# Joint stage: the last batch's output products ahead of the second-to-last unit's quantised products

## What was changed

Only step 7 and the tail behind it change.
- **TensorE**: in step 7 the output products of both image tiles come ahead of unit 6's `turn_q`, and those of the text tile between `turn_q(6)` and `ternary(6)`. The text products go to PSUM bank 4 (`text_out`) and wait for the last `masked` in place of `add(6)`.
- **VectorE**: `split_y(7)` comes ahead of `scale(6)`; `add(6)` moves out of the step, behind the residuals and sums of all three last tiles; `agent_norm_sums(6)` comes behind `split_unit(one)`.
- **ScalarE**: `agent_norm(6)` comes behind `unit_norm(three)` and `round_unit(two)`, and so directly ahead of `scaled_rows(one)`; **GpSimd**: `agent_root(6)` behind `unit_root(three)`.

No operation is added or taken away.

```diff
--- before.py
+++ after.py
@@ -826,6 +826,10 @@
             bank = (0, 1, 4)[u - LAST] if u >= LAST else 2
             return ps[:, bank, :].bitcast(BF16)[:, 0:len(unit(u)) * D]
 
+        def text_out(b):
+
+            return ps[:, 4 if b == LAST else 2, 0:D]
+
         def out_rows(b, t):
 
             return ps[:, 3, 0:D] if b == LAST and t else ps[:, 6, t * D:t * D + D]
@@ -999,9 +1003,12 @@
                 mm.then_inc(wo_done, 1)
 
             def output_text(b):
-                pe.wait_ge(h2_done, b)
+                if b == LAST:
+                    pe.wait_ge(masked, NP * B)
+                else:
+                    pe.wait_ge(h2_done, b)
                 for j in range(NP):
-                    mm = split_products(nc, ps[:, 2, 0:D], y_hi_text[:, j, :], y_lo_text[:, j, :],
+                    mm = split_products(nc, text_out(b), y_hi_text[:, j, :], y_lo_text[:, j, :],
                                         wo_hi[:, j, :], wo_lo[:, j, :], j == 0, j == NP - 1)
                 mm.then_inc(wo_done, 1)
 
@@ -1086,12 +1093,14 @@
                     rotate(u)
                 if is_batch(b + 1):
                     projections(b + 1)
-                elif is_unit(u):
+                if b == LAST:
+                    output(b, 0)
+                    output(b, 1)
                     turn_q(u)
+                    output_text(b)
                     ternary(u)
-                if is_batch(b):
-                    if is_batch(b + 1):
-                        pe.wait_ge(gate_read, 2 * (b + 1) + 1)
+                elif is_batch(b):
+                    pe.wait_ge(gate_read, 2 * (b + 1) + 1)
                     output(b, 0)
                 if b == -1:
                     ffn_weights()
@@ -1099,7 +1108,7 @@
                     denominators(b + 1)
                     scores(b + 1, 0)
                     spread_out(b + 1)
-                if is_batch(b):
+                if is_unit(b):
                     output(b, 1)
                     if ends(b):
                         output_text(b)
@@ -1250,9 +1259,9 @@
             unit_norm(one)
             unit_norm(two)
             round_unit(one)
+            unit_norm(three)
+            round_unit(two)
             agent_norm(LAST - 1)
-            round_unit(two)
-            unit_norm(three)
             scaled_rows(one)
             round_unit(three)
             scaled_rows(two)
@@ -1349,7 +1358,7 @@
             def residual_text(b):
                 dve.wait_ge(wo_done, wo_count(b + 1))
                 r = hres[:, text_tile(b), :]
-                nc.vector.tensor_tensor(r, ps[:, 2, 0:D], r, ALU.add).then_inc(res_done, 1)
+                nc.vector.tensor_tensor(r, text_out(b), r, ALU.add).then_inc(res_done, 1)
 
             def ffn_weights():
                 dve.wait_ge(w_in, 16 * (3 + FC))
@@ -1470,13 +1479,15 @@
                     agent_norm_sums(u - 1)
                 if 1 <= b + 2 < B:
                     rows_split(nc, g, dve, b + 2)
+                if b == LAST:
+                    split_y(b)
                 if is_unit(u):
                     scale(u)
                 if b == -1:
                     ffn_weights()
                 if is_batch(n):
                     phi(n, 0)
-                if is_batch(b):
+                if is_unit(b):
                     split_y(b)
                 if is_batch(n):
                     phi(n, 1)
@@ -1490,7 +1501,7 @@
                     phi(n, 3)
                 if b == 0:
                     ffn_split()
-                if is_unit(u):
+                if is_unit(u) and b < LAST:
                     add(u)
                 if is_batch(n):
                     invert(n)
@@ -1506,10 +1517,11 @@
                 dve.wait_ge(wo_done, wo_count(LAST) + 1 + t)
                 residual_tile(LAST, t).then_inc(res_done, 1)
                 unit_sums(u)
-            agent_norm_sums(LAST - 1)
             residual_text(LAST)
             unit_sums(three)
+            add(LAST - 1)
             split_unit(one)
+            agent_norm_sums(LAST - 1)
             split_unit(two)
             scale(one)
             agents(LAST - 2)
@@ -1586,8 +1598,8 @@
             one, two, three = parts
             unit_root(one)
             unit_root(two)
+            unit_root(three)
             agent_root(LAST - 1)
-            unit_root(three)
             for u in parts:
                 agent_root(u)
 
```

## The computation

```
h = concatenate([tok_mixer(x), txt], axis=1)                    # 8 x 288 x 256

h = h + linear_attention(layernorm(h))                          # 8 heads of 64
    # q, k = elu(x Wq)+1, elu(x Wk)+1;  S, z: running sums decayed by sigmoid(decay_log)
    # y = (q S) / (q z) * sigmoid(x Wg + b);  returns y @ W_O.T

h = h + ffn(layernorm(h))
    # xh = x @ Hadamard;  scale = max|xh| / 7 per row;  q = clip(round(xh/scale), -8, 7)
    # returns (q * scale) @ ternary(weight).T

h = h + agent_attention(layernorm(h))                           # over a whole batch
h = h + mixture_of_experts(layernorm(h))                        # 8 experts, 2 taken, and shared ones
return h
```

## The kernel as it stood

| | |
|---|---|
| median of 3 runs | 694.28 us (693.92, 694.28, 697.61) |
| the profiled execution's own time | 695.29 us |
| its span, first to last instruction | 693.5 us |
| PE busy | 578.4 us, 83% of the span |
| PE weight loads | 460.5 us, 66% |
| DVE busy | 446.0 us, 64% |
| ACT busy | 259.8 us, 37% |
| POOL busy | 212.9 us, 31% |
| mean granted TensorE clock | 0.908 |

### Profiler output for the unedited kernel

The page is one execution under the profiler, slowest core; times in us unless marked ns, Lnnn a source line. Parts: engine busy times, 40 slices in busy tenths (PEclk is TensorE's granted clock), DMA queues, the critical chain, the costliest instruction groups (busy, mean ns, idle before and its releaser), DMA issues. The chain is left out here.

```text
span 693.5 us, 10750 instructions
## 1 busy us (share of the span) xinstructions
PE 578.4 (83%) x3633; PEld 460.5 (66%) x3633; DVE 446.0 (64%) x1062; ACT 259.8 (37%) x545; POOL 212.9 (31%) x291
## 2 busy tenths in 40 slices
PE   4889857789999999988988967652999799999883
PEld 4566535658686768777777755331779699998782
DVE  1388897576877777778887868548768442232156
ACT  1512212335262636354554434500431055555410
POOL 2336455121010111011111112833101377777600
PEclk9999986799999999999999986565899899999997
DMA  6211011100000000000000051401200133333376
GB/s 198 88 46 46 30 61 47 46 1 1 1 1 1 2 1 1 1 1 1 1 1 1 1 172 56 115 0 46 76 17 1 38 99 107 102 106 100 94 226 197
DMA packets 27441, 36.97 MB, mean 53 GB/s; under 512 B 4542, under 2 KB 22783, under 8 KB 27391
## 3 DMA queue, kind: packets, MB, share of 16 engines
q1 hardware_dynamic: 23166, 24.78, 11.7%
q0 software_dynamic: 4224, 11.54, 5.3%
HBM read 25.95 MB, written 10.35 MB: 52 GB/s over the span
## 5 line engine op out<-in xcount | busy, mean ns | idle before, releaser
L611 PE MATMUL ps<-b_x_hi,wa_hi 128*128 128x288 f32 x192 | 59.8, 311 | 7.0 <-DVE w1raw L1307 3.0
L1532 POOL TENSOR_TENSOR c_rstd<-c_ve,mhalf 128x2 f32<-128x2 f32 (+2 forms) x20 | 13.4, 671 | 154.5 <-DVE c_ve L510 154.5
L2460 DVE TENSOR_TENSOR w1raw<-ps,w1raw 128x192 f32<-128x192 f32 x43 | 15.4, 358 | 68.6 <-ACT w1raw L2261 67.0
L612 PE MATMUL ps<-b_x_lo,wa_hi 128*128 128x288 f32 x192 | 58.3, 303 | 0.0
L613 PE MATMUL ps<-b_x_hi,wa_lo 128*128 128x288 f32 x192 | 58.0, 302 | 0.0
L2520 POOL DMA_INDIRECT kv<-x_rows,r_src_i x43 | 41.7, 970 | 28.4 <-DVE r_src_i L2382 11.1
L2147 PE MATMUL ps<-w,w1raw 96*128 x172 | 44.7, 382 | 1.2 <-ACT w1raw L2273 1.2
L1578 POOL TENSOR_TENSOR w1raw<-w1raw 128x288 f32<-128x288 f32 x16 | 15.3, 978 | 97.7 <-DVE w1raw L1307 97.7
L1168 ACT CAST b_y_hi<-b_yt 128x256 fp32r<-128x256 f32 x32 | 12.8, 399 | 86.5 <-DVE b_yt L1289 86.5
L611 PEld LDWEIGHTS ps<-b_x_hi,wa_hi 128*128 128x128 f32 x192 | 37.6, 196 | 10.0 <-DVE w1raw L1307 4.4
L1301 DVE TENSOR_TENSOR w1raw<-ps,decay 128x1024 f32<-128x1024 f32 x32 | 38.6, 1206 | 7.9 <-PE ps L967 7.9
(11 more groups left out here) (380 smaller groups left out, 1614.6 us busy)
## 6 DMA issues: line engine op xcount, KB each, us to landing
d_x_hi<-y_rows SPq DMA_DIRECT2D x18, 256.0 KB, 4.1
w1raw<-in_W_t SPq DMA_DIRECT2D x8, 384.0 KB, 5.9
x_rows<-w1raw SPq DMA_DIRECT2D x6, 384.0 KB, 2.5
a_xt<-in_x_t SPq DMA_DIRECT2D x8, 256.0 KB, 3.4
a_xfl<-in_x_flat SPq DMA_DIRECT2D x8, 256.0 KB, 2.7
out<-hres SPq DMA_DIRECT2D x16, 128.0 KB, 3.7
w<-in_W_t SPq DMA_DIRECT2D x8, 192.0 KB, 4.1
w1raw<-in_Ws_t SPq DMA_DIRECT2D x1, 768.0 KB, 10.5
```

The lines of the kernel that those rows point to most:

```text
L611: nc.tensor.matmul(out, x_hi, w_hi, start=start, stop=False)
L612: nc.tensor.matmul(out, x_hi, w_lo, start=False, stop=False)
```

## Timing with the edit

Run time went down by 0.53%.

Over 20 runs each, the median went from 695.38 to 692.38 us; the ratio is 0.9947 with an interval of 0.9923 to 0.9970, so the change is worth about half a per cent, 2 to 5 us of the 695. The time forecast was 690.9 in a range of 689.8 to 693.3. Of the 1.5 us between forecast and median, 1.1 lie in the base: the forecast was counted from the 694.28 of three runs, and 20 runs of before give 695.38. The rest is 3.4 us of gain forecast against 3.0 between the medians.

What follows compares the result with a forecast made beforehand. The prediction took the end of the joint stage, with TensorE and VectorE waiting on each other, as the bound. Steps gave 3.12 us, overlaps 0.32 more, taken as 3.4: 694.28 to 690.9 us, range 689.8 to 693.3.

Steps and rivals of the forecast that it cites:

- The place at which the gain is read: Start of the turn of tile one's integers on TensorE, 427.07 before, forecast at 423.95 ahead of the overlap correction.
- Each step of VectorE's clock: Predicted VectorE schedule of the joint stage's end, from y_lo at 408.93 to tile one's quantising at 423.31.
- the joints: Four places where an independent instruction starts 0.08 us before the one ahead ends; 0.32 us back, 3.12 to 3.44.
- What is late next: Unit 6's agent norm on ScalarE, at 420.30 for 1.10 us, now ahead of tile one's scaled rows, which could start earlier.
- The cover for the copy: The text tile's 12 products (1.4 us at 2.4 GHz) hide ScalarE's copy, which cost TensorE a 0.68 us pause.
- The clock: TensorE's granted clock may fall in the 1.7 us stop; if back 4.1 us after 408.97, only 0.2 us is lost.
- The first rival: TensorE stays at 1.2 GHz through part or all of the output products: gain only 0.7 to 2.9 us; chance 0.21.
- the near one of its two ends: Clock back 4.1 us after output products start, 0.2 us lost; the other end, low throughout, loses 2.7 of 3.4.
- The second rival: Clock at 2.4 GHz when the last tiles' relay of turns starts: 0.15 to about 0.5 us more gain; chance 0.18.
- Slower: Clock stays low until the agent stage is over; its product groups lose 2.5 us, giving 696.1 us; chance 0.04.
- the same roots in another order: GpSimd's roots, including unit 6's agent root behind tile three's, were only reordered; no extra time was priced.
- would have undone the order: Said of the text products' old wait for add(6), replaced by the last mask; no size given.

Runs made afterwards that it cites:

- e7: After, with unit 6's agent norm on ScalarE moved behind tile one's scaled rows and tile three's rounding; last take to agent stage 27.29 us (after 28.44), time 691.22 us.
- e4: After, with the text tile's output products behind unit 6's quantised products; last take to agent stage 30.15 us (after 28.44), time 692.43 us.
- e5: After, with 12 unread products filling TensorE's pause ahead of the output products; last take to agent stage 28.27 us (after 28.44), time 689.91 us.
- e3: After, with only the rests of y back behind scale(6); last take to agent stage 30.92 us (after 28.44), time 693.15 us.
- e6: After, with the rests of y back behind scale(6) and 20 unread products in TensorE's pause; last take to agent stage 27.93 us, time 693.52 us.
- e1: After, with add(6) back ahead of the three last residuals; last take to agent stage 32.57 us (before 31.81), time 696.16 us.
- e2: After, with TensorE's order as before, unit 6's turn and products first; last take to agent stage 33.61 us (before 31.81), time 694.45 us.
- e8: After, with unit 6's agent work moved behind the last tiles' urgent steps, unit 5's agents and ScalarE reordered; last take to agent stage 26.61 us, time 688.90 us.
- e10: After, unchanged, profiled and run once more; last take to agent stage 28.43 us (first 28.44), time 692.25 us.
- e9: After, with unit 6's add and agent part ahead of the text's residual; last take to agent stage 28.73 us (after 28.44), time 700.47 us (before 702.99).

## Looking back

### Why the prediction was right

- **The place at which the gain is read** held: the turn of tile one's integers came 3.35 earlier, the end of the stage 3.37, against a sum of 3.12 to 3.44 and a forecast of 3.4.
- **Each step of VectorE's clock** lay within 0.25 us (after's times less 1.60): `y_lo` done 408.95 for 408.93, the idle ahead of the quantising 1.09 for 1.1, the residuals at 412.74, 414.01 and 415.39 for 412.80, 414.07 and 415.34, `add(6)` at 416.66 for 416.61, the agent norm at 420.17 for 420.30, tile three's rests at 422.01 for 422.26, tile one's quantising at 423.06 for 423.31. The steps taken to their listed ends run late by the joints that the sum then gave back in one figure. Two slips: 411.04, 408.97 and 423.95 hold 0.04 us of handing over from engine to engine that no row is given for (the trace after has 0.04 to 0.06 at these places), and the lower end of the range, 690.9 less 0.5 and 0.4, is 690.0 and not 689.9.
- **What is late next** was named rightly: e7 took it away and gained 1.0 to 1.15.
- **The cover for the copy**, 0.68, is shown by e4 with 0.67.
- **The clock**: it fell, came back some 3.5 us after the output products began (4.1 was taken), and cost 0.17 (e5; "0.2" in the prediction). The first rival's condition, a low clock under part of the output products, came true in after as well, for about two thirds of the image tiles' products; its price, 0.5 to 2.7 of the 3.4, did not, as VectorE's pace hides the low clock there. It was paid in e3's order. The prediction put that rival at 0.21 by looking at the products alone; that the earlier `y_lo` goes with a shorter time at the low clock, it did not see: it entered the move of the rests as 1.0 us of earlier start against 1.1 of VectorE's idling. e3 and e6 show the start to be worth nothing with the clock held. It took the near one of its two ends because the clock of before had come back 4.1 us after steady products began; in e3 it took 6.0, so that the near end came true is in part luck.
- **The second rival**, a faster relay at 2.4 GHz, did not come: the clock was low there again, and tile three's add waited 0.50 for TensorE, in before 0.15.
- **Slower**: the clock came back with the last agent sums (434.6), as in before (436.7). It fell sooner within the agent stage's first group of four products, which took 1.50 us (at 437.40) in place of 1.23. That is a small part of what this rival had priced, and it does not last: the group of 36 products behind it starts 3.38 earlier than in before, counted from the last `take`. But each half alone has a longer stretch than before (e1, e2), which the prediction did not work out; it only said that the old wait "would have undone the order".
- **Missed**: the prediction has GpSimd do "the same roots in another order". One of them took 1.1 us longer (below); it cost nothing, as ScalarE used it 4.6 us after it was done.

On the total, 0.53% by the ratio lies just over half a per cent, as the forecast of 3.4 lay just under 3.47: the runs can't tell which side is right, the stretch says 3.37. Nor does the time by itself choose the forecast: the median of 692.38 lies closer to the first rival's 692.5 than to 690.9. It is the ratio to before (2 to 5 us, over that rival's middle of 1.8), the stretch, and the 0.17 of e5 that do.

### What to carry to other kernels

When one engine's products are pulled ahead of another unit's, the consumer's order has to be turned with them, or the first wait just moves: replay both lists together, and look for the cover that a moved step gives to a chain on other engines. Price an earlier start of TensorE not only in time but also by the pause that it shortens and by the clock behind it, and see whether the next engine paces the products anyway, for then the clock hardly matters. Then read which instruction is late next in the new order; here moving work that nobody needs yet behind the last tiles brought about half as much again (e8 against e5, both with the clock at 2.4 GHz: 1.66).

### What the runs showed of the hardware

**The same pause, two clocks.** With the same 1.7 us of TensorE's pause and the same work ahead of it, the granted clock fell in after, e1, e4 and e10 and did not in e7, e8 and e9. The output products in e10 and in e7 (windows of one us, the same columns):

```profile
411.00:412.00 1.00, 1.00 (x7) 0.50 1.03 316
```

```profile
411.00:412.00 1.00, 0.97 (x8) 1.00 0.99 355
```

So the same stretch can go either way. Where the clock fell it came back 3.5 to 3.6 us after the first output product in all four. The prediction had no row for a shift of that point from run to run and cited the Trainium skill (TensorE: Matmul & The Clock Gate, Part 1, What you observe), which gives about half a microsecond either way; the spread of these four lies within it.

**GpSimd beside the rests of y.** The root of unit 5's agent norm, before and after (timeline, GpSimd):

```profile
407.69 0.69 POOL L1532 TENSOR_TENSOR c_rstd<-c_ve,mhalf 128x2 f32<-128x2 f32 x1 [6.81 <-DVE c_ve L510]
```

```profile
409.30 1.80 POOL L1544 TENSOR_TENSOR c_rstd<-c_ve,mhalf 128x2 f32<-128x2 f32 x1 [6.81 <-DVE c_ve L510]
```

It took 0.69 beside the row maxima (read from PSUM) and 1.80 beside the rests of y, which read two operands from SBUF for 1.22 us. It was 1.80 in all nine profiles with the rests in their new place, and 0.69 and 0.70 in e3 and e6, where they stand later. In after the root ended at 411.10, 0.55 after the rests of y. The Trainium skill (SBUF — State Buffer, SBUF: two separate sides) says that a VectorE instruction with two SBUF inputs and a GpSimd instruction that reads SBUF exclude each other for a whole instruction; the trace agrees, with 1.1 us more for the root.
